# Two gated cross-attention blocks on one core: normalisation on ScalarE, and the next batch's input turned ahead of the last down product

## The chip, the core and the metric

The kernel runs on one core of a Trainium2 chip. The core has five engines that run side by side and meet at semaphores: TensorE (PE, matrix products and transposes; PEld is its weight load), VectorE (DVE), ScalarE (ACT), GpSimd (POOL) and SyncE (SP, which only issues DMAs here). SBUF is the on-chip memory, PSUM the eight banks into which TensorE writes. The metric is the device time of one launch in microseconds; lower is better. Before the change it is 1383.75 us, the median of 3 runs from 1377.93 to 1384.61.

## The reference, cut to what matters

The program works on 4 batches of 512 tokens with 256 features. A first part (cross-attention, a quantised linear map, a second attention with 16 heads) gives `x3` and, normalised, the input of the second part. That second part is the one touched here: two layers of

```python
h = shift_token(x)                       # second half of the features from the token before
q, k, v = split(h @ wqkv); q, k = l2norm(q) * qs, l2norm(k) * ksc; q, k = rotary_xpos(q, k)
x = x + local_attention(q, k, v) @ wo    # 8 heads of 64, windows of 128 tokens, two windows seen
h = shift_token(x)
h = (h - mean) / sqrt(var + 1e-5) * lg + lb
a, g = split(h @ w1 + b1); x = x + (a * gelu(g)) @ w2 + b2
```

for each of the 4 batches, and at the end `x3 + tanh(g) * x`.

## The kernel before

Everything is written by hand, engine by engine, with named semaphores (`Signal`). A matrix product in full precision is made of three products of split values: each operand has a `_hi` part (rounded, written by ScalarE or VectorE) and a `_lo` part (the rest, by VectorE or GpSimd), and lines 1538 to 1540 issue hi x hi, lo x hi and hi x lo.

Phase A (to about 600 us) is the first part and the attention of the first batch of the second. Phase B is what the change touches. It is a loop of eight iterations (`loop_b`, line 541): iteration i makes the attention of item i and the FFN of item i - 1, where items 0 to 3 are the batches in layer 0 and 4 to 7 the same in layer 1; the last has FFN alone. Some iterations are written out (those in which weights of the next layer are loaded), others run in a hardware loop.

In an iteration the order of the steps of each engine is a list, `sequence_b`; each engine has handlers for some of the steps and skips the others. An attention step is ("a", name, tile), an FFN step ("f", name, ...). There are 4 tiles of 128 tokens. The steps that matter:

- ("a", "yt"): SyncE loads the item's input `y_in`; TensorE turns it (8 transposes, line 1552) into banks 0 and 1; ScalarE writes `hT_hi`, VectorE `hT_lo`.
- ("f", "wo"): TensorE projects the last tile of the item before out (12 products), VectorE adds it to `r1`. ("f", "ln"), ("f", "sh"): statistics of `r1`, exchanged between the halves (shifted by a token) by small TensorE products; GpSimd makes `frstd` of them (lines 749 and 751).
- ("a", "q", t): TensorE makes q, k (12 products) and values (6) of tile t; ScalarE squares q and k and copies the values; VectorE sums the squares (line 1339), multiplies by the rotary tables (`roped`, `rotated`) and, in ("a", "sum", t), adds them into `qk`. GpSimd makes the inverse norms (`rnorm`, line 813) and multiplies `qk` by them (line 825). Below, q0 to q3 stand for the products of the four tiles. From q2 on TensorE waits until `rotated` of two tiles before is done, since they share banks.
- ("f", "hn"): `hn = (r1 - mean) * frstd`, eight instructions of 128x128 on VectorE (line 1473), and `first`, the normalised zero, for the token ahead of the first. ("f", "ft"): TensorE turns `hn` (a first product of `first`, then two groups of 4 transposes), ScalarE and VectorE split it into `fT`.
- ("a", "tt", t): TensorE turns `qk` of tile t; ScalarE copies `qT`, VectorE `kT`.
- Then four windows with scores, maximum (VectorE), exponential (ScalarE), the division (GpSimd), transposes and value products, with the FFN's gate and up products laid between; at the end ("f", "down", 0) and ("f", "down", 1), 36 products each, of which VectorE adds the result to `r2`; in ("f", "store") ScalarE issues the store, in layer 1 after VectorE has made the output of it (line 1510).

SyncE runs ahead: its only limits are the semaphores it waits for. It issues `y_in` of the next item once the squares of the present one are summed, since `squares` lies in the same place.

## Time and profile before

| | |
|---|---|
| runs, median (lowest to highest) | 1383.75 us (1377.93 to 1384.61) |
| profiled execution: time, span | 1372.22 us, 1370.4 us |
| TensorE busy | 1115.7 us, 81% |
| VectorE busy | 867.5 us, 63% |
| ScalarE busy | 597.6 us, 44% |
| GpSimd busy | 453.9 us, 33% |
| mean granted TensorE clock | 0.883 of full speed |

The durations come from the one profiled execution, whose span runs from its first to its last instruction. Busy times overlap, so they don't add up to the span; what counts is the chain of waits. Times in a row of the timeline are the start from the span's begin and the length; in square brackets stands how long the engine was idle before it and for whom.

### The profile page before, as it was taken

To read this page: it belongs to the slowest core of one execution; us is meant where nothing else is said; L and a number is where in the kernel's file an instruction comes from. 1 tells how busy PE (TensorE), PEld (TensorE's weight loads), DVE (VectorE), ACT (ScalarE), POOL (GpSimd) and SP (SyncE) were. 2 spreads that over 40 slices of the span, in tenths; PEclk is the share of its full clock that TensorE was granted. 3 is DMA by queue.
4 is the path that set the end of the run, shared out by engine and by line. 5 is a ranking of instruction groups with operands and counts; after the bars stand their busy time and mean duration, and the time that the engine had idled before them with its cause. 6 is when DMAs were issued, how large, how long until landed. Compare 5 with 4: busy or idle time off the path is not lost.

```text
span 1370.4 us, 19139 instructions
## 1 busy us (share of the span) xinstructions
PE 1115.7 (81%) x6618; PEld 796.7 (58%) x6618; DVE 867.5 (63%) x2238; ACT 597.6 (44%) x1275; POOL 453.9 (33%) x347
## 2 busy tenths in 40 slices
PE   5558889889988789877878897897978887887867
PEld 4445445545444443566666685675776676675756
DVE  3646776776786675449538558568538548548643
ACT  3213455455464447523623634635533624624611
POOL 2320220320221211207416517426407517427512
PEclk8868899799796887969999999998979999999978
DMA  3032023113132100110000001000110100000000
GB/s 119 12 69 44 13 56 58 43 44 52 36 109 47 39 32 17 62 55 13 19 17 1 31 17 55 23 32 20 47 55 0 47 17 23 23 15 31 0 31 16
DMA packets 25950, 49.27 MB, mean 36 GB/s; under 512 B 6288, under 2 KB 17040, under 8 KB 25872
## 3 DMA queue, kind: packets, MB, share of 16 engines
q1 hardware_dynamic: 18960, 39.88, 11.2%
q10 hardware_dynamic: 6912, 8.39, 1.8%
q8 instruction: 44, 0.72, 0.2%
q14 instruction: 34, 0.28, 0.1%
HBM read 27.02 MB, written 8.39 MB: 26 GB/s over the span
## 4 chain that ended last, share of the span: by engine, by line
PE 54%; DVE 21%; ACT 9%; issue 7%; POOL 4%; SPq 1%; DMA 1%; ACTq 0%; DVEq 0%; POOLq 0%
PE bank L1538 11%; PE bank L1539 9%; PE bank L1540 9%; PE bank L1787 4%; PE bank L1552 4%; PE bank L1676 4%; PE bank L1709 4%; PE bank L1777 3%; DVE nmax L1278 3%; PE bank L1769 2%; ACT prob L1029 2%; DVE sumsq L1339 2%; POOL rnorm L813 1%; DVE roped L1344 1%; DVE rotated L1355 1%
## 5 line engine op out<-in xcount | busy, mean ns | idle before, releaser
L1278 DVE TENSOR_REDUCE nmax<-bank 128x1 f32<-128x512 f32 x256 | 167.9, 682 | 47.5 <-PE bank L1676 46.9
L977 ACT ACTIVATE p<-bank 128x512 f32<-128x512 f32 x256 | 146.1, 595 | 106.6 <-PE bank L1696 104.2
L813 POOL TENSOR_TENSOR rnorm<-sumsq_f,half_neg 128x16 f32<-128x16 f32 x32 | 92.9, 2902 | 276.9 <-DVE sumsq_f L1350 276.9
L831 POOL TENSOR_TENSOR prob<-prob,erec 128x512 f32<-128x512 f32 (+1 forms) x128 | 121.7, 953 | 165.7 <-DVE erec L1398 163.6
L1676 PE MATMUL bank<-kstack,qstack 48*128 48x512 f32 x256 | 125.4, 538 | 50.5 <-DVE nmax L1278 34.0
L1676 PEld LDWEIGHTS bank<-kstack,qstack 48*128 48x128 f32 x256 | 48.7, 206 | 139.9 <-DVE nmax L1278 87.0
L1696 PE MATMUL bank<-qstack,kstack 50*128 50x512 f32 x256 | 127.1, 540 | 0.6 <-ACT p L977 0.6
L1538 PE MATMUL bank<-wqkv_hi,hT_hi 128*128 128x512 f32 x192 | 88.6, 461 | 43.4 <-DVE hT_lo L1108 21.5
L749 POOL TENSOR_TENSOR vareps<-meanvar,ln_eps 128x4 f32<-128x4 f32 x16 | 3.2, 199 | 289.1 <-DVE meanvar L1117 289.1
L1538 PE MATMUL bank<-fT_hi,w_hi 128*128 128x512 f32 x192 | 86.2, 449 | 11.9 <-DVE gelu L1493 10.4
L1777 PE MATMUL bank<-identx,prob 128*128 128x128 f32 x448 | 65.2, 285 | 32.6 <-ACT probT L2004 18.8
L1539 PE MATMUL bank<-wqkv_lo,hT_hi 128*128 128x512 f32 x192 | 84.3, 439 | 0.0
L1540 PE MATMUL bank<-wqkv_hi,hT_lo 128*128 128x512 f32 x192 | 83.9, 437 | 0.0
L1709 PE MATMUL bank<-p,v 128*32 128x512 f32 x512 | 82.8, 724 | 0.0
L1777 PEld LDWEIGHTS bank<-identx,prob 128*128 128x128 f32 x448 | 48.9, 143 | 55.0 <-issue 34.3
L1539 PE MATMUL bank<-fT_lo,w_hi 128*128 128x512 f32 x192 | 80.0, 417 | 0.0
L1540 PE MATMUL bank<-fT_hi,w_lo 128*128 128x512 f32 x192 | 79.6, 415 | 0.0
L1029 ACT ACTIVATE prob<-roped,nmax 128x256 f32<-128x256 f32 (+1 forms) x128 | 60.2, 472 | 37.2 <-DVE nmax L1390 37.1
L854 POOL TENSOR_TENSOR hidT_lo<-gelu,hidT_hi 128x512 fp32r<-128x512 f32 x48 | 61.6, 1284 | 44.7 <-DVE hidT_hi L1496 44.7
L1769 PE MATMUL bank<-kT,qT 64*128 64x256 f32 (+1 forms) x512 | 67.4, 378 | 10.3 <-DVE rotated L1355 5.2
L1538 PEld LDWEIGHTS bank<-wqkv_hi,hT_hi 128*128 128x128 f32 x192 | 41.8, 218 | 57.7 <-DVE rotated L1355 21.8
L1029 ACT ACTIVATE prob<-rotated,nmax 128x256 f32<-128x256 f32 (+1 forms) x128 | 60.3, 473 | 29.9 <-DVE nmax L1390 28.1
(259 smaller groups left out, 2913.0 us busy)
## 6 DMA issues: line engine op xcount, KB each, us to landing
kstack<-kpT_hi SPq DMA_DIRECT2D x64, 64.0 KB, 2.3
qstack<-qpT_hi SPq DMA_DIRECT2D x64, 64.0 KB, 2.3
y_in<-stream SPq DMA_DIRECT2D x8, 512.0 KB, 4.8
r<-stream SPq DMA_DIRECT2D x8, 512.0 KB, 3.2
wqkv_raw<-in_wqkv SPq DMA_DIRECT2D x2, 1536.0 KB, 7.7
w_raw<-in_w SPq DMA_DIRECT2D x2, 1536.0 KB, 6.5
xb<-in_x ACTq DMA_DIRECT2D x4, 512.0 KB, 3.8
cb<-in_ctx ACTq DMA_DIRECT2D x4, 512.0 KB, 5.0
```

Source lines behind the costliest of these rows:

```text
L813: pool.tensor_tensor(rnorm[:], sumsq_f[:], half_neg[:], ALU.pow).then_inc(rnorm_done.sem, 1)
L831: pool.tensor_tensor(prob[:, c, :, lo:], prob[:, c, :, lo:], erec[:, n, :].unsqueeze(2).to_broadcast([P, 2, 2 * P - lo]), ALU.mult).then_i ...
L977: act.activation(p1[:, n % XRING, (k % XG) * SEQ:(k % XG + 1) * SEQ], bank[:, 5 + k % 2, :], ACT.Exp).then_inc(p1_done.sem, 1)
L1029: last = act.activation(prob[:, c, i, lo:], masked[c][:, i, lo:], ACT.Exp, bias=nmax[:, n, i:i + 1], scale=-1.0, accum_out=esum[:, n, i:i ...
L1278: dve.tensor_reduce(nmax1[:, qt, col:col + 1], bank[:, 3 + i % 2, :], X_AXIS, ALU.max, negate=True).then_inc(nmax1_done.sem, 1)
L1538: pe.matmul(out, lh, rh, start=start and k == 0, stop=False)
L1539: pe.matmul(out, lh, rl, start=False, stop=False)
L1540: last = pe.matmul(out, ll, rh, start=False, stop=stop and k == n - 1)
L1676: pe.matmul(bank[:, 3 + i % 2, :], qstack[rows, g, jj, tile_of(qt)], kstack[rows, g, jj, :], start=True, stop=True).then_inc(s1_psum.sem, 1)
L1696: pe.matmul(bank[:, 5 + k % 2, :], kstack[rows, g, jj, tile_of(kt)], qstack[rows, g, jj, :], start=True, stop=True).then_inc(s1T_psum.sem, 1)
L1709: last = pe.matmul(bank[32 * j:32 * j + XV, 2, :], v1[:, it % 2, kt, 8 * (j // 2) + 2 * g + j % 2, :], p1[:, (XH * it + n) % XRING, j * SE ...
L1777: last = pe.transpose(bank[:, first_bank + c % 2, tile_of(2 * i + k)], prob[:, c, i, tile_of(k)], ident)
```

## The change

The step that turns the input becomes ("n", "yt"), where `n` is the item of the next iteration (`after`). On TensorE, ScalarE and VectorE it stands ahead of ("f", "down", 1), the last down product; on SyncE, where it is the load, ahead of the first window. The first item of the loop is turned before the loop. The last iteration with attention is written out behind the loop, as it turns nothing.

The normalisation is made by ScalarE as `frstd * r1 + nmr`, with `nmr = -mean * frstd`: VectorE makes `nmean` (minus the mean), GpSimd one more product, `nmr`, behind `frstd`; `first` is its element 0. ("f", "hn") stands behind ("a", "q", 1) now. The copies of `kT` for tiles 0 and 1 go from VectorE to ScalarE (`tt_copies`). In the diff `f_sh` is GpSimd's, the added `f_hn` ScalarE's, the removed one VectorE's, and the last piece but one stands in TensorE's `f_ft`.

```diff
 def sequence_b(engine):
-    third = [("a", "q", 2), ("f", "ft")]
-    if engine in ("dve", "act"):
-        third.reverse()
...
-    seq = [("a", "yt"), ("f", "wo"), ("f", "ln"), ("a", "q", 0), ("f", "sh"), ("a", "sum", 0), ("f", "hn"), ("a", "q", 1), ("a", "sum", 1), ("wo",), *third,
-           *fourth, ("f", "res"), ("a", "tt", 1), ("f", "gate", 0), ("f", "gate", 1), ("a", "sum", 3)]
+    seq = [("f", "wo"), ("f", "ln"), ("a", "q", 0), ("f", "sh"), ("a", "sum", 0), ("a", "q", 1), ("f", "hn"), ("a", "sum", 1), ("wo",)]
     if engine == "pe":
+        seq += [("a", "q", 2), ("f", "ft"), ("a", "q", 3), ("a", "tt", 0)]
+    elif engine == "act":
+        seq += [("f", "ft"), ("a", "q", 2), ("a", "tt", 0), ("a", "q", 3)]
+    elif engine == "dve":
+        seq += [("f", "ft"), ("a", "q", 2), ("a", "tt", 0), ("a", "sum", 2), ("a", "q", 3)]
...
+    if engine == "sp":
+        seq.append(("n", "yt"))
     window(0, {1: [("f", "up", 0)], 2: [("f", "up", 1)]})
...
-                ("wqkv",), ("a", "pv", 3), ("f", "down", 1), ("w1",), ("w2",), ("f", "store")])
+                ("wqkv",), ("a", "pv", 3), ("n", "yt"), ("f", "down", 1), ("w1",), ("w2",), ("f", "store")])
...
+def after(att):
+    return None if att is None or isinstance(att, int) and att == 2 * BATCH - 1 else att + 1
...
-            with eng.Fori(BATCH + 1, 2 * BATCH) as b:
+            with eng.Fori(BATCH + 1, last) as b:
                 emit(b, b - 1, 1)
+            emit(last, last - 1, 1)
...
                 def f_sh(it):
                     pool.wait_ge(f_meanvar.sem, f_meanvar.at(it, 1))
                     reciprocal_root(f_vareps, f_rstd, it, 1, fmeanvar[:].rearrange("p a t c -> p (a t) c")[:, :, 1], fvareps[:], frstd[:], 2 * TT)
+                    pool.wait_ge(nmean_done.sem, nmean_done.at(it, 1))
+                    pool.wait_ge(f_rstd.sem, f_rstd.at(it, 1))
+                    pool.tensor_tensor(nmr[:], nmean[:], frstd[:], ALU.mult).then_inc(f_rstd.sem, 1)
...
+                def f_hn(it):
+                    act.wait_ge(f_rstd.sem, f_rstd.at(it, 2))
+                    for j in range(KD):
+                        for t in range(TT):
+                            n = j * TT + t
+                            last = act.activation(hn[:, t, j * P:(j + 1) * P], r1[:, t, j * P:(j + 1) * P], ACT.Identity,
+                                                  bias=nmr[:, n:n + 1], scale=frstd[:, n:n + 1])
+                        last.then_inc(hn_done.sem, 1)
...
+                def tt_copies(it, t):
+                    a_tt(it, t)
+                    if t < 2:
+                        act.wait_ge(kT_psum.sem, kT_psum.at(it, t + 1))
+                        act.activation(kT[:, :, t * P:(t + 1) * P], bank[:, 6, :].rearrange("p (k n) -> p k n", k=KI), ACT.Copy).then_inc(kT_done.sem, 1)
...
-                def f_hn(it):
-                    dve.wait_ge(f_rstd.sem, f_rstd.at(it, 1))
-                    for j in range(KD):
-                        for t in range(TT):
-                            last = dve.tensor_scalar(hn[:, t, j * P:(j + 1) * P], r1[:, t, j * P:(j + 1) * P], fmeanvar[:, j, t, 0:1],
-                                                     frstd[:, j * TT + t:j * TT + t + 1], ALU.subtract, ALU.mult)
-                        last.then_inc(hn_done.sem, 1)
...
+                    dve.wait_ge(f_meanvar.sem, f_meanvar.at(it, 1))
+                    dve.tensor_scalar(nmean[:], fmeanvar[:].rearrange("p a t c -> p (a t) c")[:, :, 0], -1.0, None, ALU.mult).then_inc(nmean_done.sem, 1)
...
                         if j == 0:
-                            pe.wait_ge(first_done.sem, first_done.at(it, 1))
-                            pe.matmul(bank[:, 5, 0:1], ones_row[:], first[:], start=True, stop=True).then_inc(first_psum.sem, 1)
+                            pe.wait_ge(f_rstd.sem, f_rstd.at(it, 2))
+                            pe.matmul(bank[:, 5, 0:1], ones_row[:], nmr[0:1, 0:1], start=True, stop=True).then_inc(first_psum.sem, 1)
...
+                a_yt(1)
                 loop_b(pe, emit)
```

What this does to the order of VectorE at the end of an iteration (`COMPARE_AND_BRANCH` ends the body of the loop). Before:

```order
L1108 TENSOR_TENSOR oT_lo<-bank,oT_hi 128x512
L1502 TENSOR_TENSOR r<-bank,r 128x512
L544 REGISTER_ALU
L544 COMPARE_AND_BRANCH
L1108 TENSOR_TENSOR hT_lo<-bank,hT_hi 128x512 x2
L1414 TENSOR_TENSOR r<-bank,r 128x256
```

and in the changed kernel, at the same place:

```order
L1139 TENSOR_TENSOR oT_lo<-bank,oT_hi 128x512
L1139 TENSOR_TENSOR hT_lo<-bank,hT_hi 128x512 x2
L1524 TENSOR_TENSOR r<-bank,r 128x512
L557 REGISTER_ALU
L557 COMPARE_AND_BRANCH
L1445 TENSOR_TENSOR r<-bank,r 128x256
```

The split of the turned input stands ahead of the addition of the last down product (line 1502, now 1524) instead of behind it. TensorE's transposes of `y_in` and ScalarE's `hT_hi` move in the same way.

VectorE between the statistics of `r1` and the second tile's `qk`, before:

```order
L1466 BN_AGGR fmeanvar<-fstats 128x2 x8
L1374 TENSOR_TENSOR qk<-roped,rotated 128x1024
L1473 TENSOR_SCALAR hn<-r,fmeanvar,frstd 128x128 x4
L1477 SCALAR_TENSOR_TENSOR first<-fmeanvar,frstd 1x1
L1473 TENSOR_SCALAR hn<-r,fmeanvar,frstd 128x128 x4
L1339 TENSOR_REDUCE sumsq<-squares 128x16
L1344 TENSOR_TENSOR roped<-bank,rope_c 128x1024
L1350 TENSOR_SCALAR sumsq_f<-sumsq 128x16
L1355 TENSOR_TENSOR rotated<-bank,rope_s 128x16x32 x2
L1374 TENSOR_TENSOR qk<-roped,rotated 128x1024
```

and now:

```order
L1497 BN_AGGR fmeanvar<-fstats 128x2 x8
L1500 TENSOR_SCALAR nmean<-fmeanvar 128x8
L1405 TENSOR_TENSOR qk<-roped,rotated 128x1024
L1370 TENSOR_REDUCE sumsq<-squares 128x16
L1375 TENSOR_TENSOR roped<-bank,rope_c 128x1024
L1381 TENSOR_SCALAR sumsq_f<-sumsq 128x16
L1386 TENSOR_TENSOR rotated<-bank,rope_s 128x16x32 x2
L1405 TENSOR_TENSOR qk<-roped,rotated 128x1024
```

Nothing of the normalisation but `nmean` stands between the two tiles any more.

ScalarE from the second tile's squares to the second `qT`, before:

```order
L1007 ACTIVATE squares<-bank 128x1024
L1012 ACTIVATE val<-bank 128x512
L869 ACTIVATE fT_hi<-bank 128x512 x2
L1007 ACTIVATE squares<-bank 128x1024
L1012 ACTIVATE val<-bank 128x512
L1020 ACTIVATE qT<-bank 128x4x128
L1007 ACTIVATE squares<-bank 128x1024
L1012 ACTIVATE val<-bank 128x512
L1020 ACTIVATE qT<-bank 128x4x128
```

and now:

```order
L1022 ACTIVATE squares<-bank 128x1024
L1027 ACTIVATE val<-bank 128x512
L1091 ACTIVATE hn<-r,nmr,frstd 128x128 x8
L884 ACTIVATE fT_hi<-bank 128x512 x2
L1022 ACTIVATE squares<-bank 128x1024
L1027 ACTIVATE val<-bank 128x512
L1035 ACTIVATE qT<-bank 128x4x128
L1120 ACTIVATE kT<-bank 128x4x128
L1022 ACTIVATE squares<-bank 128x1024
L1027 ACTIVATE val<-bank 128x512
L1035 ACTIVATE qT<-bank 128x4x128
L1120 ACTIVATE kT<-bank 128x4x128
```

The eight `hn` stand ahead of the split of their turned form, and each of the first two `qT` is followed by its `kT`.

## Rows read from the trace of the kernel before

**Rows 1.** The page's chain of work that ended last, by engine.

```profile
PE 54%; DVE 21%; ACT 9%; issue 7%; POOL 4%; SPq 1%; DMA 1%; ACTq 0%; DVEq 0%; POOLq 0%
```

**Rows 2.** Stretches: length, busy time (instructions) of PE, PEld, DVE, ACT, POOL, clock, DMA.

```profile
813.00:910.10 97.10, 82.12 (x555) 67.01 (x555) 67.22 (x194) 46.80 (x106) 46.22 (x33) 0.96 0.09 34
```

**Rows 3.** Groups by form, second half: busy us, mean ns, idle before, for whom.

```profile
L1538 PE MATMUL bank<-wqkv_hi,hT_hi 128*128 128x512 f32 x168 | 76.8, 457 | 41.6 <-DVE hT_lo L1108 21.5 <-DVE rotated L1355 20.1
```

**Rows 4.** Timeline of TensorE where an iteration begins: start, length, instruction, [idle before].

```profile
809.57 1.04 PE L1552 MATMUL bank<-identx,y_in 128*128 128x128 f32 x8
...
813.04 0.50 PE L1538 MATMUL bank<-wqkv_hi,hT_hi 128*128 128x512 f32 x1 [1.01 <-DVE hT_lo L1108]
```

**Rows 5.** Timeline of TensorE: first products of the other iterations, and one turn.

```profile
714.94 0.50 PE L1538 MATMUL bank<-wqkv_hi,hT_hi 128*128 128x512 f32 x1 [0.91 <-DVE hT_lo L1108]
...
910.08 0.47 PE L1538 MATMUL bank<-wqkv_hi,hT_hi 128*128 128x512 f32 x1 [1.17 <-DVE hT_lo L1108]
...
1010.60 1.97 PE L1552 MATMUL bank<-identx,y_in 128*128 128x128 f32 x8 [0.60 <-DMA y_in<-stream]
...
1021.03 0.79 PE L1538 MATMUL bank<-wqkv_hi,hT_hi 128*128 128x512 f32 x1 [5.90 <-DVE hT_lo L1108]
...
1122.79 0.80 PE L1538 MATMUL bank<-wqkv_hi,hT_hi 128*128 128x512 f32 x1 [2.91 <-DVE hT_lo L1108]
...
1222.47 0.50 PE L1538 MATMUL bank<-wqkv_hi,hT_hi 128*128 128x512 f32 x1 [2.87 <-DVE hT_lo L1108]
```

**Rows 6.** Timeline of TensorE, same iteration as rows 4, to the first scores.

```profile
826.30 0.40 PE L1540 MATMUL bank<-wqkv_hi,hT_lo 128*128 128x512 f32 x1
...
827.80 1.31 PE L1552 MATMUL bank<-identx,hn 128*128 128x128 f32 x8
831.98 0.69 PE L1538 MATMUL bank<-wqkv_hi,hT_hi 128*128 128x512 f32 x1 [2.87 <-DVE rotated L1355]
...
837.85 1.03 PE L1552 MATMUL bank<-identx,qk 128*128 128x128 f32 x8
...
844.42 0.72 PE L1769 MATMUL bank<-kT,qT 64*128 64x128 f32 x8 [0.78 <-DVE rotated L1355]
```

**Rows 7.** Timeline of VectorE in that iteration.

```profile
811.70 1.29 DVE L1108 TENSOR_TENSOR hT_lo<-bank,hT_hi 128x512 fp32r<-128x512 f32 x2 [1.23 <-ACT hT_hi L869]
...
824.63 2.69 DVE L1473 TENSOR_SCALAR hn<-r,fmeanvar,frstd 128x128 f32<-128x128 f32 x4 [1.81 <-POOL frstd L751]
...
830.66 1.27 DVE L1355 TENSOR_TENSOR rotated<-bank,rope_s 128x512 f32<-128x512 f32 x2
...
840.66 1.21 DVE L1339 TENSOR_REDUCE sumsq<-squares 128x16 f32<-128x1024 f32 x1
...
842.99 1.28 DVE L1355 TENSOR_TENSOR rotated<-bank,rope_s 128x512 f32<-128x512 f32 x2
```

**Rows 8.** Timeline of GpSimd in that iteration.

```profile
822.57 0.30 POOL L749 TENSOR_TENSOR fvareps<-fmeanvar,ln_eps 128x8 f32<-128x8 f32 x1
822.95 1.64 POOL L751 TENSOR_TENSOR frstd<-fvareps,half_neg 128x8 f32<-128x8 f32 x1
824.55 1.90 POOL L825 TENSOR_TENSOR qk<-qk,rnorm 128x1024 f32<-128x1024 f32 x1
```

**Rows 9.** Timeline of VectorE where the layer changes.

```profile
1020.89 0.41 DVE L1414 TENSOR_TENSOR r<-bank,r 128x256 f32<-128x256 f32 x1
```

**Rows 10.** Groups by form of ScalarE: busy us, mean ns of one.

```profile
L1081 ACT ACTIVATE gelu<-bank,b 128x512 f32<-128x512 f32 x48 | 31.8, 686 | 15.8 <-PE bank L1540 13.7 <-POOL hidT_lo L854 1.9
...
L1020 ACT ACTIVATE qT<-bank 128x512 f32<-128x512 f32 x32 | 19.1, 597 | 77.3 <-PE bank L1552 77.3
...
L1029 ACT ACTIVATE prob<-roped,nmax 128x128 f32<-128x128 f32 x32 | 12.5, 391 | 5.8 <-DVE nmax L1390 5.8
```

**Rows 11.** Timelines of VectorE and TensorE in the last iteration.

```profile
1325.19 3.13 DVE L1473 TENSOR_SCALAR hn<-r,fmeanvar,frstd 128x128 f32<-128x128 f32 x4 [2.04 <-POOL frstd L751]
...
1328.52 0.55 PE L1962 MATMUL bank<-first,ones_row 1*128 1x1 f32 x2 [6.42 <-DVE first L1477]
```

More of the change, by code:

```diff
@@ L362, in build @@
         frstd = at(123168, "frstd", [P, 2 * TT])
-        first = at(123200, "first", [1, 1])
+        nmr = at(123200, "nmr", [P, 2 * TT])
+        nmean = at(53888, "nmean", [P, 2 * TT])
         ones_row = at(123232, "ones_row", [1, P])
@@ L682, in a_yt @@
                 def a_yt(it):
-                    if isinstance(it, int) and it == 1:
-                        return
                     sp.wait_ge(sumsq_done.sem, sumsq_done.at(it, 0))
@@ L716, in emit @@
                 def emit(att, ffn, layer, **weights):
-                    handlers = {("a", "yt"): a_yt, ("f", "res"): lambda it: f_res(it, att, layer),
+                    handlers = {("n", "yt"): a_yt, ("f", "res"): lambda it: f_res(it, att, layer),
                                 ("wqkv",): w_wqkv, ("wo",): w_wo, ("w1",): w_w1, ("w2",): w_w2}
-                    run_steps(SEQ_B["sp"], handlers, a=att, f=ffn, **weights)
+                    run_steps(SEQ_B["sp"], handlers, a=att, f=ffn, n=after(att), **weights)
                 loop_b(sp, emit)
@@ L858, in emit @@
                     handlers = {("a", "q"): a_q, ("a", "sum"): a_sum, ("a", "rec"): a_rec, ("f", "sh"): f_sh, ("f", "res"): lambda it: f_res(it, layer), ("f", "up"): f_up}
-                    run_steps(SEQ_B["pool"], handlers, a=att, f=ffn, **weights)
+                    run_steps(SEQ_B["pool"], handlers, a=att, f=ffn, n=after(att), **weights)
                 pool.wait_ge(resid_stored.sem, resid_stored.at(BATCH, 0))
@@ L1097, in emit @@
                     handlers[("w2_0",)] = lambda ly: split_weight("w2", ly)
-                    run_steps(SEQ_B["act"], handlers, a=att, f=ffn, **weights)
+                    run_steps(SEQ_B["act"], handlers, a=att, f=ffn, n=after(att), **weights)
+                a_yt(1)
                 loop_b(act, emit)
@@ L1519, in emit @@
                     handlers[("w2_0",)] = lambda ly: split_weight("w2", ly)
-                    run_steps(SEQ_B["dve"], handlers, a=att, f=ffn, **weights)
+                    run_steps(SEQ_B["dve"], handlers, a=att, f=ffn, n=after(att), **weights)
                     if "wqkv" in weights:
@@ L1527, in _ @@
                 dve.wait_ge(zeros_set.sem, 1)
+                a_yt(1)
                 loop_b(dve, emit)
@@ L1995, in emit @@
                                 ("f", "down"): lambda it, tp: f_down(it, tp, layer), ("w1",): w_w1}
-                    run_steps(SEQ_B["pe"], handlers, a=att, f=ffn, **weights)
+                    run_steps(SEQ_B["pe"], handlers, a=att, f=ffn, n=after(att), **weights)
+                a_yt(1)
                 loop_b(pe, emit)
```

24 lines of the change are left out of this document (12 added, 12 removed).

## The prediction

> **What bounds the kernel now.** I read the page's chain first: TensorE holds 54% of the path and VectorE 21% [rows 1]. So TensorE is to be followed, and the question is for whom it waits. The second half (8 iterations, of which 7 hold attention for one batch and the FFN of the one before) repeats almost to the hundredth; the stretches view shows for one of them 97.1 us with TensorE busy 82, VectorE 67, ScalarE 47 [rows 2]. ScalarE has the room. The groups by line then name two waits at the products with `wqkv`: 21.5 us for VectorE's `hT_lo` and 20.1 us for its `rotated` [rows 3]. The change aims at both, so I read TensorE's order of time around each.
>
> First wait, the start of an iteration: the turn of `y_in` stands after the last down product (809.57), ScalarE and VectorE must split its result, and q0, the first q/k product, starts at 813.04 after 1.01 us idle [rows 4]. The other five starts lost 0.91, 1.17, 5.90, 2.91 and 2.87 us [rows 5]. Second wait, in every iteration: after the turn of `hn`, q3 idles 2.87 us for `rotated` [rows 6]; 20.1 / 2.87 makes that all seven. VectorE is late there because its eight normalising instructions stand ahead of q1's rotation, and the first four of them take 2.69 us [rows 7], while GpSimd runs its 1.90 us product over `qk` from 824.55 on [rows 8].
>
> **The change, part one: the turn of y.** Removed: the idle in [rows 4, 5]. The turn itself (0.8 us of TensorE) only moves ahead of the last down product, whose 4.4 us then hide both splits (VectorE's takes 1.29 [rows 7], ScalarE's a little less). `y_in` is there: SyncE issues its load in the middle of the iteration before, as it did; only at the change of layer does the load leave its place behind the two large weight loads, which removes the 0.60 us of 1010.60 [rows 5] too. Behind q0 the value products still wait for VectorE's addition to `r1`; that starts when the output product ends, while the q/k products run 2.8 us, so it is covered. Five ordinary starts: 0.91 + 1.01 + 1.17 + 2.91 + 2.87 = 8.9 us. The start at 1122.79 also ran at the lower of TensorE's two clock levels, 1.2 instead of 2.4 GHz (first product 0.80 us against 0.50 [rows 5]); I count 1 us for that. At the change of layer VectorE is busy splitting weights until 1019.7, and its addition to `r1` comes at 1020.89 [rows 9]. There the q/k products can go ahead of it but the value products can't: 0.4 of the wait, 2.8 of products and some 1.3 at the lower level are saved, 4.5 in all; bounds 1.5 (the value products start it all again) and 7.
>
> **Part two: normalisation on ScalarE.** Worked on the iteration that starts at 813.04, which I let start at the same moment.
> - `frstd` ends at 824.59 [rows 8]. A third GpSimd instruction on 128x8 follows (the first such takes 0.30): 824.95. VectorE adds one small instruction for minus the mean, 0.16, ready long before.
> - Eight ScalarE instructions on 128x128 with two per-partition operands: not in the trace. The nearest row is the 128x128 exponential with one, 391 ns; what a second costs I estimate by gelu (686, one) less a plain copy (597, none), 89 ns [rows 10]. Bounds 0.39 and 0.48 each, 3.1 to 3.8 for eight; I take 3.2, nearest the row. The first four are ready at 826.6, all at 828.15.
> - No table load is added: the switches between gelu and exponential stay where they were. If each iteration needed one, it would be 1.3 us.
> - TensorE ends q2 at 826.6 [rows 6], turns the first half, waits for the second and ends at 828.9. `rotated` is no obstacle: without `hn` q1's 3.6 us of VectorE work runs straight on and ends about 826.5. q3 starts at 828.9 instead of 831.98, 3.1 earlier.
> - q3 took 5.87 us (831.98 to 837.85), because it began at the lower level after the idle (0.69 us the first [rows 6]); at 0.23 each, as q0 to q2 ran, the 18 take 4.15. Its end moves from 837.85 to 833.05, 4.8 earlier.
> - The copies of `kT` for the first two tiles are now ScalarE's, behind those of `qT` (0.60 each). Turn of tile 0 at 833.5, `qT` to 834.1, `kT` to 834.6, squares of q3 1.0 more: 835.55. VectorE then needs 3.6 for q3, as from 840.66 to 844.27 [rows 7]: 839.15. The first score product comes 0.15 later, 839.3 instead of 844.42 [rows 6].
> That is 5.1 earlier. VectorE saves another 0.6 there, as its second `kT` copy is gone too; the windows behind are bound now by one, now by the other. I take 5.2 an iteration, 36.4 for seven; bounds 3.1 (the start of q3 alone) and 5.9.
>
> What could spoil it is a new collision on VectorE: the small floor over `sumsq` now falls into GpSimd's `qk` product. Bounds: 0, and 1.7 us, the stall that `hn` shows. With 1.7 `rotated` would end at 828.2, still before 828.9, and 0.6 would come through behind it. I take 0.
> The Trainium skill (SBUF — State Buffer, Who interferes with whom) has VectorE's tensor_scalar and GpSimd exclude each other for a whole instruction, and ScalarE never wait. By that rule the stall at `hn` goes, as assumed, but the floor, a tensor_scalar too, inherits it: 0.6 less in each iteration, and 1335 instead of 1331.
>
> **The last iteration**, FFN alone, has the normalisation on the path: 3.13 us for the first four on VectorE, from 1325.19, and TensorE waits until 1328.52 [rows 11]. On ScalarE from 1325.5 all eight are done at 1328.75, against 1329.4: 1 us gained, with the half that waits.
>
> **Sum.** 36.4 + 8.9 + 1 + 4.5 + 1 = 51.8 us off the profiled execution's 1372.22 (span 1370.4): 1320.4. The median of the runs is 1383.75, 0.84% above that execution; scaled alike, 1383.75 - 52.2 = 1331.5.
>
> **Rivals.**
> - ScalarE eats the gain of part two. If one normalising instruction takes 0.85 us rather than 0.4, all eight end at 831.7 and q3 starts at 832.4, no earlier than now; only part one and the 0.6 of `kT` remain, 14.4 + 4 = 18 us: 1365. For it: the same work is 331 ns on VectorE, and ScalarE does fT, squares, values and both copies in order behind it. Against: the 391 ns row. Chance 0.13.
>   The Trainium skill (ScalarE: Activation LUTs, Rules for kernel authors) would keep additions and multiplications on VectorE; this rival is what that rule would make of the time.
> - Part one gives nothing, since another wait takes its place: the value products of q0 wait for `r1`, for which VectorE, in the last layer, first finishes the output (1.28 us). Then 14.4 falls away: 1346. Against: that work ends about when the output product does. The case that the turn isn't really ahead, because `y_in` comes late, has the same price; the load has some 50 us, so I give both 0.10.
> - Slower: the stall moves with the instruction. If each of the eight on ScalarE stands as long as VectorE's longest (2.35 us), they end at 843.8, q3 starts at 844.5, 12.5 later than now, seven times: 87 less 14 is 73 us more, 1457. It decides from where the eight take more than 10.5 us, 1.3 each (2 us an iteration use up part one). For it: one row of VectorE only; against: ScalarE's own rows beside GpSimd work are as short as alone. Chance 0.03.
> - It doesn't matter at all, because the windows behind set the pace: 1383. Against: the first window starts with products that wait for q3's rotation. Chance 0.02.
>
> **How the numbers follow.** Forecast 1331.5 with 0.72, its own range 1318 (5.9 an iteration, 7 at the change of layer, a median as low as the fastest run) to 1345 (3.8, 1.5). The range to be given reaches into the second and first rivals, 1316 to 1352, and leaves out about 0.18. A measurement here tells 0.5%, 7 us. Forecast and the first two rivals are faster by more: 0.95; no change 0.02; slower 0.03.
>
> **What would show it.** In the changed kernel's profile: no idle for `hT_lo` at q0; the turn of `y_in` ahead of the last 36 down products; eight ScalarE `hn` at about 0.4 us; q3 some 15.9 us behind q0 instead of 18.9, without a wait for `rotated`; the first score 26.3 behind q0 instead of 31.4; iterations of some 91 us instead of 97 to 98. It is wrong if q3 waits as long for the turn of `hn` as it did for `rotated`, if a table load stands at `hn`, or if idle of the same size turns up in the windows.

## The result, and the profile after

The changed kernel takes 1314.63 us (median of 4 runs, 1313.99 to 1317.8) against 1380.84 for the kernel before (4 runs, three of which are those that stand ahead of the prediction): a ratio of 0.9531, interval 0.9484 to 0.9579. Measured a second time it came to 1322.77 (6 runs, 1307.26 to 1326.53) against 1371.85: 0.9631, interval 0.9584 to 0.9679. These are two readings of one kernel, and their intervals don't touch. In the profiled executions the difference lies ahead of the loop, in phase A, which the change doesn't touch. Stretches of the two profiled executions from the start to the first q0 (length; busy time of PE, PEld, DVE, ACT, POOL; clock), first that of the first measurement:

```profile
0.00:604.00 604.00, 480.23 (x2534) 282.30 (x2538) 391.73 (x860) 270.15 (x528) 118.24 (x107) 0.85 0.21 50
```

And that of the second:

```profile
0.00:618.00 618.00, 501.61 (x2538) 292.64 (x2538) 391.71 (x860) 270.89 (x528) 118.41 (x107) 0.80 0.21 49
```

VectorE did the same work in the same time; TensorE's granted clock was 0.85 in the one and 0.80 in the other, and the stretch 14 us longer. In the fourteen profiles of this study it lasts from 598.5 to 618.5 us, at a clock of 0.85 in the shortest three and 0.80 to 0.82 in the longest three. So kernels are compared below by their **loop**: from the start of the first q0 product to the end of the span. The two executions of the changed kernel have loops of 1312.2 - 604.01 = 708.2 and 1324.5 - 618.11 = 706.4 us; the kernel before, whose own loop was 1370.4 - 608.88 = 761.5, was also run twice (below). The change is worth 53 to 55 us there; the prediction's sum was 51.8.

The page's chain by engine, for [rows 1]; VectorE's share fell from 21% to 16%:

```profile
PE 55%; DVE 16%; ACT 12%; POOL 7%; issue 5%; SPq 1%; DMA 1%; POOLq 0%; ACTq 0%; DVEq 0%
```

The stretch of the iteration that [rows 2] show, now 90.7 us instead of 97.1:

```profile
792.90:883.60 90.70, 81.00 (x556) 66.57 (x555) 62.59 (x182) 50.73 (x116) 46.70 (x34) 0.96 0.10 36
```

The group of [rows 3], second half. Of 41.6 us of waiting 10.0 are left, 6.9 of which belong to the very first q0:

```profile
L1561 PE MATMUL bank<-wqkv_hi,hT_hi 128*128 128x512 f32 x168 | 70.5, 420 | 10.0 <-DVE hT_lo L1139 6.9 <-DVE r L1445 3.1
```

TensorE's timeline of that iteration (start, length, instruction, [idle before]), for [rows 4, 6]. The turn of `y_in` stands ahead of the last down product (787.08), q0 follows the output product without idle, and q3 starts 15.73 us behind it, waiting only 0.22 and 0.57 for `hn`. The first score comes 26.64 behind q0, where it was 31.38:

```profile
786.23 1.09 PE L1575 MATMUL bank<-identx,y_in 128*128 128x128 f32 x8
787.08 0.36 PE L1561 MATMUL bank<-w_hi,hidT_hi 128*128 128x256 f32 x1
...
792.89 0.40 PE L1561 MATMUL bank<-wqkv_hi,hT_hi 128*128 128x512 f32 x1
...
806.67 0.38 PE L1985 MATMUL bank<-nmr,ones_row 1*128 1x1 f32 x2 [0.22 <-ACT hn L1091]
...
808.20 0.66 PE L1575 MATMUL bank<-identx,hn 128*128 128x128 f32 x4 [0.57 <-ACT hn L1091]
808.62 0.48 PE L1561 MATMUL bank<-wqkv_hi,hT_hi 128*128 128x512 f32 x1
...
812.89 1.03 PE L1575 MATMUL bank<-identx,qk 128*128 128x128 f32 x8
814.75 1.06 PE L1575 MATMUL bank<-identx,qk 128*128 128x128 f32 x8 [0.83 <-ACT kT L1120]
...
819.53 0.72 PE L1792 MATMUL bank<-kT,qT 64*128 64x128 f32 x8 [0.89 <-DVE rotated L1386]
...
833.32 1.09 PE L1800 MATMUL bank<-identx,prob 128*128 128x128 f32 x4 [3.25 <-ACT probT L2028]
```

ScalarE's timeline at the normalisation. Eight `hn` take 3.18 us, and the squares of q2 follow at 809.39:

```profile
804.97 3.18 ACT L1091 ACTIVATE hn<-r,nmr,frstd 128x128 f32<-128x128 f32 x8 [2.05 <-POOL nmr L859]
...
809.39 1.02 ACT L1022 ACTIVATE squares<-bank 128x1024 f32<-128x1024 f32 x1
```

GpSimd's, for [rows 8]. The product over `qk` begins just as `hn` does, and ScalarE is not held up by it:

```profile
804.73 0.20 POOL L859 TENSOR_TENSOR nmr<-nmean,frstd 128x8 f32<-128x8 f32 x1
804.89 1.91 POOL L837 TENSOR_TENSOR qk<-qk,rnorm 128x1024 f32<-128x1024 f32 x1
```

VectorE's, for [rows 7]. The stall that `hn` had is now the floor's, 1.84 us, where the floor takes 0.17 at q0 and q2 and 0.36 at q3:

```profile
799.20 0.17 DVE L1381 TENSOR_SCALAR sumsq_f<-sumsq 128x16 f32<-128x16 f32 x1
...
804.99 1.84 DVE L1381 TENSOR_SCALAR sumsq_f<-sumsq 128x16 f32<-128x16 f32 x1
806.74 1.28 DVE L1386 TENSOR_TENSOR rotated<-bank,rope_s 128x512 f32<-128x512 f32 x2
```

### The profile page after: what moved, and what is told of

It is laid out like the page before. It is cut to its first block, busy times and chain, and to the rows that moved or that the text cites. A ratio compares the mean times of both kernels' runs of the same rounds, so it can differ in the third digit from the quotient of the medians.

```text
span 1312.2 us, 19023 instructions
## 1 busy us (share of the span) xinstructions
PE 1091.4 (83%) x6614; PEld 784.9 (60%) x6618; DVE 836.4 (64%) x2160; ACT 627.4 (48%) x1353; POOL 457.3 (35%) x355
## 4 chain that ended last, share of the span: by engine, by line
PE 55%; DVE 16%; ACT 12%; POOL 7%; issue 5%; SPq 1%; DMA 1%; POOLq 0%; ACTq 0%; DVEq 0%
PE bank L1561 10%; PE bank L1562 9%; PE bank L1563 9%; PE bank L1810 5%; PE bank L1575 5%; PE bank L1732 4%; PE bank L1699 4%; DVE nmax L1309 3%; PE bank L1800 3%; POOL rnorm L825 2%; PE bank L1792 2%; ACT prob L1044 2%; SPq L621 1%; PE bank L1652 1%; ACT L1044 1%
## 5 line engine op out<-in xcount | busy, mean ns | idle before, releaser
L1699 PE MATMUL bank<-kstack,qstack 48*128 48x512 f32 x256 | 122.5, 525 | 54.4 <-DVE nmax L1309 38.7
L1719 PE MATMUL bank<-qstack,kstack 50*128 50x512 f32 x256 | 123.9, 525 | 0.6 <-ACT p L992 0.6
L1800 PE MATMUL bank<-identx,prob 128*128 128x128 f32 x448 | 67.8, 290 | 36.4 <-ACT probT L2028 21.6
L1561 PE MATMUL bank<-wqkv_hi,hT_hi 128*128 128x512 f32 x192 | 82.2, 428 | 12.2 <-DVE hT_lo L1139 6.9
L1732 PE MATMUL bank<-p,v 128*32 128x512 f32 x512 | 79.5, 697 | 0.0
L1562 PE MATMUL bank<-wqkv_lo,hT_hi 128*128 128x512 f32 x192 | 79.3, 413 | 0.0
L1563 PE MATMUL bank<-wqkv_hi,hT_lo 128*128 128x512 f32 x192 | 79.0, 412 | 0.0
L1022 ACT ACTIVATE squares<-bank 128x1024 f32<-128x1024 f32 x32 | 32.8, 1026 | 85.9 <-PE bank L1563 85.9
```

The lines of the kernel that those rows point to most:

```text
L1561: pe.matmul(out, lh, rh, start=start and k == 0, stop=False)
L1562: pe.matmul(out, lh, rl, start=False, stop=False)
L1563: last = pe.matmul(out, ll, rh, start=False, stop=stop and k == n - 1)
L1699: pe.matmul(bank[:, 3 + i % 2, :], qstack[rows, g, jj, tile_of(qt)], kstack[rows, g, jj, :], start=True, stop=True).then_inc(s1_psum.sem, 1)
L1719: pe.matmul(bank[:, 5 + k % 2, :], kstack[rows, g, jj, tile_of(kt)], qstack[rows, g, jj, :], start=True, stop=True).then_inc(s1T_psum.sem, 1)
L1732: last = pe.matmul(bank[32 * j:32 * j + XV, 2, :], v1[:, it % 2, kt, 8 * (j // 2) + 2 * g + j % 2, :], p1[:, (XH * it + n) % XRING, j * SE ...
```

## The experiments

All times are in us. First q0 and span are read from each profile; loop is their difference. The table has all runs; they are told one by one behind it.

| kernel | first q0 | span | loop | ratio to the kernel before (interval) |
|---|---|---|---|---|
| before | 608.88 | 1370.4 | 761.5 | |
| before, again | 614.63 | 1376.5 | 761.9 | 1.0033 (0.9999 to 1.0068) |
| changed | 604.01 | 1312.2 | 708.2 | 0.9531 (0.9484 to 0.9579) |
| changed, again | 618.11 | 1324.5 | 706.4 | 0.9631 (0.9584 to 0.9679) |
| e1: turn of y alone | 614.99 | 1359.0 | 744.0 | 0.9863 (0.9823 to 0.9902) |
| e2: normalisation alone | 610.59 | 1334.0 | 723.4 | 0.9759 (0.9690 to 0.9827) |
| e3: hn on VectorE, new place | 618.46 | 1348.2 | 729.7 | 0.9735 (0.9675 to 0.9796) |
| e9: as e3, floor later | 607.94 | 1325.7 | 717.8 | 0.9667 (0.9608 to 0.9725) |
| e4: floor later | 608.99 | 1315.2 | 706.2 | 0.9570 (0.9527 to 0.9614) |
| e5: kT copies on VectorE | 601.54 | 1320.8 | 719.3 | 0.9696 (0.9654 to 0.9737) |
| e6: b2 added later | 598.52 | 1296.1 | 697.6 | 0.9529 (0.9493 to 0.9564) |
| e7: last output product early | 607.18 | 1315.2 | 708.0 | 0.9551 (0.9489 to 0.9612) |
| e8: e4, e6, e7, and w1 early | 605.40 | 1301.5 | 696.1 | 0.9492 (0.9450 to 0.9534) |
| e10: e8, statistics early | 605.14 | 1301.8 | 696.7 | 0.9505 (0.9445 to 0.9564) |

**The yardstick: both kernels again.** No edit.

> The changed kernel itself, unchanged, as the measure for the runs beside it and for how much one execution differs from the next. Theory (its gain is in the code behind the first 600 us, and not in the clock that one execution was granted): a ratio of 0.951 to 0.957 to the kernel before, and 89.5 to 90.8 us for an ordinary iteration again, with the first score 26.6 us behind q0. Rival (a part of the measured gain, some 5 us, came from a better clock in the first 600 us of the profiled execution): a ratio of 0.956 to 0.962.

> The kernel before itself, unchanged. In the profiles so far the code ahead of the loop, the same in all of them, ended between 598.5 and 618.5 us, while the loop of the changed kernel took 708.2 and 706.4 us in two executions. Theory (executions differ by the clock in the first 600 us; the loop repeats): from the first q0 to the end 759 to 764 us again, as against 761.5 in the first profile. Rival (the loop's time differs from execution to execution just as much): below 755 or above 768.

The loops are 706.4 and 761.9, within 2 us of the first executions, while the first q0 moved by 14 and 6 us. So the loop repeats to 2 us, and two loops that differ by less are taken as equal below; whole times of the same kernel differed by up to 1% with the clock ahead of it. The rival for the changed kernel (a ratio of 0.956 to 0.962) was nearer than the theory, and even it was passed.

**e1: only the turn of y** (the kernel before, with the sequence, `after` and the calls before the loop as in the change).

```diff
-    seq = [("a", "yt"), ("f", "wo"), ("f", "ln"), ("a", "q", 0), ...
+    seq = [("f", "wo"), ("f", "ln"), ("a", "q", 0), ...
-                ("wqkv",), ("a", "pv", 3), ("f", "down", 1), ...
+                ("wqkv",), ("a", "pv", 3), ("n", "yt"), ("f", "down", 1), ...
```

> The kernel before with the turn of y alone moved ahead of the last down product; normalisation and kT copies stay on VectorE. Theory (the two parts are independent, each removes its own wait): five ordinary starts give 8.9 us, the start at the lower clock 1, the change of layer 1.5 to 4.5; together 11 to 15 us, a ratio of 0.989 to 0.992 to the kernel before; q0 no longer waits for hT_lo, and q3 still waits some 2.9 us for rotated. Rival (the time at q0 is set by VectorE's addition to r1, the turn was only the last of several): under 3 us, 0.998 or more, and the value products of q0 wait in its place in every iteration.

The loop is 17.5 us shorter, somewhat more than the 11 to 15 expected. Its group of the q/k products, second half:

```profile
L1549 PE MATMUL bank<-wqkv_hi,hT_hi 128*128 128x512 f32 x168 | 73.2, 436 | 31.3 <-DVE rotated L1365 20.0 <-DVE hT_lo L1118 6.7 <-DVE r L1424 4.5
```

Of [rows 3]'s two waits `rotated` stays, whole; `hT_lo` keeps only the first start. The third entry is the value products at the change of layer, which now wait for `r1`, once and not in every iteration: the rival is out. From the first score of the fourth to that of the fifth iteration it took 108.9 instead of 113.0, so the change of layer alone is worth 4.1.

**e2: only part two** (the changed kernel with ("a", "yt") back at the start of the sequence).

```diff
-    seq = [("f", "wo"), ("f", "ln"), ("a", "q", 0), ...
+    seq = [("a", "yt"), ("f", "wo"), ("f", "ln"), ("a", "q", 0), ...
-                ("wqkv",), ("a", "pv", 3), ("n", "yt"), ("f", "down", 1), ...
+                ("wqkv",), ("a", "pv", 3), ("f", "down", 1), ...
```

> The changed kernel with the turn of y back at its old place; hn and two kT copies on ScalarE. Theory: the first score comes 4.7 us earlier behind q0 in each of seven iterations, 33 us, a further 1.3 in some of the first windows and 1 to 3 in the last iteration; together 34 to 45 us, a ratio of 0.967 to 0.975; the wait for hT_lo at q0 stays at some 20 us. Rival (part two only works because the turn of y has made room at the start of the iteration): less than 25 us, above 0.982.

The loop is 38.1 shorter than before. From q0 to the first score the seven iterations take 33.6 less; from the last of these scores to the end it is another 2.9. `hT_lo` again costs 22.6. The two parts hardly touch each other: 17.5 + 38.1 = 55.6, both together 53.3 and 55.1.

**e3 and e9: order or engine?** In e3 the eight instructions are VectorE's again, at the new place behind q1's rotation.

```diff
-                def f_hn(it):
-                    act.wait_ge(f_rstd.sem, f_rstd.at(it, 2))
...
+                def f_hn(it):
+                    dve.wait_ge(f_rstd.sem, f_rstd.at(it, 2))
+                    for j in range(KD):
+                        for t in range(TT):
+                            last = dve.tensor_scalar(hn[:, t, j * P:(j + 1) * P], r1[:, t, j * P:(j + 1) * P], fmeanvar[:, j, t, 0:1],
+                                                     frstd[:, j * TT + t:j * TT + t + 1], ALU.subtract, ALU.mult)
```

> The changed kernel, but the eight normalising instructions are VectorE's again, at their new place behind the rotation of q1; all else stays. Theory A (the order on VectorE was the fault, and any place behind q1's rotation cures most of it): VectorE has 2.7 us more to do behind q1's rotation, which ends some 13 us behind q0; hn is done about 16 behind q0, q3 starts 17 instead of 15.7 behind q0, the first score 27.5 to 29.5 instead of 26.6; 6 to 20 us slower than the changed kernel, a ratio to the kernel before of 0.957 to 0.968. Theory B (what counts is that VectorE is rid of the work): part two's gain falls away whole, first score 31 behind q0, 33 us slower than the changed kernel, 0.977.

22 us slower than the changed kernel (mean loop 707.3): more than theory A, less than B. VectorE of e3:

```profile
829.72 1.84 DVE L1372 TENSOR_SCALAR sumsq_f<-sumsq 128x16 f32<-128x16 f32 x1
831.48 1.27 DVE L1377 TENSOR_TENSOR rotated<-bank,rope_s 128x512 f32<-128x512 f32 x2
832.68 2.12 DVE L1497 TENSOR_SCALAR hn<-r,fmeanvar,frstd 128x128 f32<-128x128 f32 x8
```

Behind GpSimd's product over `qk` all eight take 2.12 us, less than ScalarE's 3.18 and less than the first four before [rows 7]. GpSimd is not idle then; its inverse norms run through all eight, as long as ever, and hold none of them up:

```profile
831.71 2.90 POOL L825 TENSOR_TENSOR rnorm<-sumsq_f,half_neg 128x16 f32<-128x16 f32 x1 [0.17 <-DVE sumsq_f L1372]
```

What is late is what stands ahead of them, the floor among it. e9 therefore moves the floor too:

```diff
-                    floor_squares(it, t)
-                    rope_odd(it, t, b)
+                    if t == 1:
+                        rope_odd(it, t, b)
+                    floor_squares(it, t)
+                    if t != 1:
+                        rope_odd(it, t, b)
```

> The changed kernel with the normalisation on VectorE behind q1's rotation, as in e3_hn_vector, and the floor over the squares of q1 behind that rotation too, as in e4_floor_late. Theory (in e3 the floor's 1.84 us beside GpSimd's product stood ahead of hn on VectorE and so on the path; on ScalarE it is beside it): hn done 1.5 us earlier, TensorE waits about 1 us for it instead of 2.65, q3 16.5 and the first score 28.5 to 29 us behind q0; the loop takes 718 to 723 us instead of e3's 729.7. Rival (the stall only moves on to the next instruction of VectorE beside that product): loop within 2 us of 729.7.

VectorE of e9; the floor takes 0.65 now, and `hn` starts 13.85 behind q0 (799.71) instead of e3's 15.05 (817.63):

```profile
813.00 0.65 DVE L1372 TENSOR_SCALAR sumsq_f<-sumsq 128x16 f32<-128x16 f32 x1
813.56 2.13 DVE L1500 TENSOR_SCALAR hn<-r,fmeanvar,frstd 128x128 f32<-128x128 f32 x8
```

And TensorE's wait for it, 2.65 in e3:

```profile
814.72 0.38 PE L1987 MATMUL bank<-nmr,ones_row 1*128 1x1 f32 x2 [1.46 <-DVE hn L1500]
```

11.9 us come back, slightly more than the theory's 6.7 to 11.7: loop 717.8, q3 16.45 and the first score 27.4 behind q0. Against e1 (744.0, VectorE in the old order) this kernel is 26.2 us faster with `hn` still on VectorE, though its `kT` copies are on ScalarE as in the changed kernel. What ScalarE adds by taking `hn` itself is e9's 717.8 less e4's 706.2, 11.6 us. Of these 8.5 lie between q0 and the first score, summed over seven iterations, and 3.4 in the last iteration, where VectorE has `hn` beside GpSimd's addition of b2:

```profile
1279.87 4.13 DVE L1500 TENSOR_SCALAR hn<-r,fmeanvar,frstd 128x128 f32<-128x128 f32 x8 [2.19 <-POOL nmr L859]
```

**e4: the floor later**, with `hn` on ScalarE (the last diff, in the changed kernel).

> The changed kernel, but VectorE makes the floor over the squares of q1 (1.84 us beside GpSimd's product over qk, against 0.17 elsewhere) behind q1's rotation instead of ahead of it. Theory (the stall is hidden: VectorE then waits for the squares of q2 anyway): the floor takes 0.2 us, q3 and the first score stay 15.7 and 26.6 us behind q0, 0 to 2 us faster than the changed kernel. Rival (the stall comes through on the chain, as the page of the skill on who interferes with whom would have it for the time): 0.6 to 1.7 us in each of seven iterations, 4 to 12 us faster.

VectorE's floor over the squares of q1 in e4:

```profile
811.57 0.64 DVE L1381 TENSOR_SCALAR sumsq_f<-sumsq 128x16 f32<-128x16 f32 x1
```

0.2 and 2 us off the two loops of the changed kernel: all but hidden. In an ordinary iteration the first score comes 26.45 instead of 26.64 behind q0. The same edit was worth 11.9 us in e3. The stall is the same 1.84 us; what it costs depends on what stands behind it on VectorE, `hn` in e3 and here instructions that wait for ScalarE:

```profile
814.05 0.69 DVE L1139 TENSOR_TENSOR fT_lo<-bank,fT_hi 128x512 fp32r<-128x512 f32 x1 [0.46 <-ACT fT_hi L884]
...
815.83 1.22 DVE L1370 TENSOR_REDUCE sumsq<-squares 128x16 f32<-128x1024 f32 x1 [0.22 <-ACT squares L1022]
```

**e5: the kT copies back on VectorE.**

```diff
-                    if t < 2:
-                        act.wait_ge(kT_psum.sem, kT_psum.at(it, t + 1))
-                        act.activation(kT[:, :, t * P:(t + 1) * P], bank[:, 6, :].rearrange("p (k n) -> p k n", k=KI), ACT.Copy).then_inc(kT_done.sem, 1)
```

> The changed kernel with the kT copies of the first two tiles back on VectorE (0.68 us each), the normalisation still on ScalarE. Theory (VectorE is the engine behind q3, it goes from the sum of q2 to the squares of q3 without idle): the first score 0.5 to 0.7 later behind q0, the first maximum up to 0.7 more, 4 to 9 us slower than the changed kernel. Rival (the copies are beside the path, since the squares come later on ScalarE when it makes them): within 2 us.

12.0 slower (11.1 and 12.9 against the two executions of the changed kernel), more than expected, and in an ordinary iteration hardly any of it ahead of the first score (26.78 against 26.64). GpSimd of e5 in the first window, the addition of b2:

```profile
824.95 2.42 POOL L864 TENSOR_TENSOR r<-r,b 128x1024 f32<-128x1024 f32 x1
```

VectorE of e5, with the second copy and the first cast:

```profile
821.00 0.68 DVE L1407 COPY kT<-bank 128x512 f32<-128x512 f32 x1
...
825.34 2.31 DVE L1515 CAST hidT_hi<-gelu 128x512 fp32r<-128x512 f32 x1
```

TensorE of e5, two waits of the first window and the second:

```profile
828.86 0.50 PE L1558 MATMUL bank<-fT_hi,w_hi 128*128 128x512 f32 x1 [1.59 <-DVE gelu L1512]
...
836.38 1.09 PE L1797 MATMUL bank<-identx,prob 128*128 128x128 f32 x4 [2.67 <-ACT probT L2025]
```

The copy itself costs 0.6. But it makes VectorE's first cast start 0.4 behind GpSimd's addition of b2 instead of just ahead of it, and beside that addition the cast takes 2.31 instead of 0.43. The first window is 15.1 us long again (821.24 to 836.38), as in the kernel before (844.42 to 859.55); without the copy it is 13.8 (819.53 to 833.32). The changed kernel shows both cases by itself. Cast and addition in the iteration just named, and then in the sixth:

```profile
823.17 0.43 DVE L1518 CAST hidT_hi<-gelu 128x512 fp32r<-128x512 f32 x1
823.24 2.64 POOL L864 TENSOR_TENSOR r<-r,b 128x1024 f32<-128x1024 f32 x1
...
1111.76 2.68 DVE L1518 CAST hidT_hi<-gelu 128x512 fp32r<-128x512 f32 x1
1111.76 2.41 POOL L864 TENSOR_TENSOR r<-r,b 128x1024 f32<-128x1024 f32 x1
```

In five of the seven iterations of its first execution, and in four of its second, the cast starts less than 0.1 ahead, and the window takes 13.8; in the others it starts with the addition or up to 0.15 behind it, takes 2.51 to 2.68, and the window takes 15.1. In e5 the cast is behind in all seven. The windows make 6.0 and 4.6 of the 11.1 and 12.9 us. Another 2.5 lie in the last iteration, which has no `kT` copies: in ten of its last microseconds (1300 to 1310) the granted clock was 0.66, against 1.00 in the changed kernel (1294 to 1304). So 8.6 and 10.4 are left for the copies; what makes these more than the windows is not traced.

**e6: GpSimd's addition of b2 behind the first window.**

```diff
-    seq += [("f", "res"), ("a", "tt", 1), ...
+    res = [("f", "res")]
+    seq += ([] if engine == "pool" else res) + [("a", "tt", 1), ...
...
+    if engine == "pool":
+        seq += res
     seq.extend([("f", "gate", 2), ("f", "gate", 3)])
```

> The changed kernel, but GpSimd adds b2 to r1 (2.64 us, just ahead of the divisions of the first window) only behind the first window. Theory (this instruction holds up the first division and hidT_lo, and VectorE's cast beside it, and with them gelu, the second table load and the copy for which TensorE waits 3.25 us): the wait in the second window falls to some 2 us, 1.2 us less in each of seven iterations, and where the lower clock after it goes too another 1.2: 8 to 17 us faster than the changed kernel. Rival (the instruction collides with VectorE at its new place, or the wait is set by ScalarE's two table loads alone): within 2 us.

TensorE of e6 at the same wait:

```profile
824.92 0.66 PE L1803 MATMUL bank<-identx,prob 128*128 128x128 f32 x4 [2.29 <-ACT probT L2031]
```

The wait in the last row of the changed kernel's TensorE timeline falls from 3.25 to 2.29, ordinary iterations from 89.6 to 88.8, the loop by 9.7. The first window now takes 12.8 to 13.0 in all seven iterations: with the addition out of the way no cast there takes longer than 0.89. The theory holds, at the low end of its range.

**e7, e8 and e10: the change of layer.** In e7 the output product of the last tile goes to the end of its own iteration:

```diff
-                ("wqkv",), ("a", "pv", 3), ("n", "yt"), ("f", "down", 1), ("w1",), ("w2",), ("f", "store")])
+                ("wqkv",), ("a", "pv", 3), ("n", "yt"), ("f", "down", 1), ("a", "wo", 3), ("w1",), ("w2",), ("f", "store")])
```

> The changed kernel, with the output product of the last tile and its addition to r1 moved from the start of the next iteration to the end of its own, right behind the last down product and so ahead of the weight work at the change of layer. Theory (at the change of layer the value products of q0 wait 3.11 us because VectorE's addition stands behind the splitting of w1 and w2, and the lower clock of the first tiles follows from it): that wait goes, the change of layer is 3 to 6 us shorter, nothing else moves: 0.2 to 0.5% under the changed kernel, a ratio to the kernel before of 0.948 to 0.952. Rival (the whole start is bound by the weights' splitting on ScalarE and VectorE, squares and sums stand behind it anyway): q3 at the change of layer starts within 1 us of the 23.9 us behind q0 that the changed kernel shows, 0.953.

Nothing gained: loop 708.0, q3 there 24.75 behind q0. The changed kernel's wait there, TensorE:

```profile
990.18 0.80 PE L1561 MATMUL bank<-wqkv_hi,hT_hi 128*128 128x512 f32 x1 [3.11 <-DVE r L1445]
```

And e7's, the only long one left:

```profile
994.94 0.59 PE L1976 MATMUL bank<-fstats,identx 128*128 128x24 f32 x2 [5.64 <-DVE fstats L1484]
```

The rival holds: the wait moved to the statistics, which stand behind the same splitting of weights. e8 moves ("w1",) ahead of the last down product and takes in e4 and e6:

```diff
-                ... ("n", "yt"), ("f", "down", 1), ("a", "wo", 3), ("w1",), ("w2",), ("f", "store")])
+                ... ("n", "yt"), ("w1",), ("f", "down", 1), ("a", "wo", 3), ("w2",), ("f", "store")])
```

> The changed kernel with four further moves: GpSimd's addition of b2 behind the first window (e6_res_late), the floor of q1 behind its rotation (e4_floor_late), the output product of the last tile at the end of its own iteration (e7_wo_early), and at the change of layer the folding and splitting of w1 ahead of the last down product instead of behind it. Theory (at the change of layer VectorE and ScalarE split w1 while TensorE waits, first for the addition to r1, in e7 for the statistics; with the 48 small products ahead of the last down product the splitting runs beside it): the loop takes 688 to 694 us instead of the 697.6 of e6_res_late, the change of layer itself (first score of the fourth to first score of the fifth iteration) 96 to 101 us instead of 103.4; a ratio to the kernel before of 0.944 to 0.951. Rival (the splitting then stands ahead of the turned input on both engines and q0 waits for that): no faster than e6_res_late, 0.953 or more.

TensorE of e8 at the change of layer:

```profile
985.89 0.59 PE L1982 MATMUL bank<-fstats,identx 128*128 128x24 f32 x2 [3.62 <-DVE fstats L1490]
```

Loop 696.1 and change of layer 102.5 (first score to first score; 105.6 and 104.2 in the changed kernel, 103.4 in e6): both short of the theory, since ("f", "ln") still waits for w2's splitting. e10 puts it ahead of that (the diff is against e8, as e8's is against e7):

```diff
-    seq = [("f", "ln"), ("a", "q", 0), ...
+    seq = [("a", "q", 0), ...
-                ... ("a", "wo", 3), ("w2",), ("f", "store")])
+                ... ("a", "wo", 3), ("a", "ln"), ("w2",), ("f", "store")])
```

> e8_best, with the statistics over r1 on VectorE moved as well, from the start of the next iteration to behind the output product of the last tile, and so ahead of the splitting of w2. Theory (in e8 the one wait left at the change of layer is TensorE's 3.6 us for these statistics, which stand behind w2's splitting, and w2 itself is only loaded then): that wait goes, the change of layer (first score to first score) takes 97 to 100 us instead of 102.5, the loop 691 to 694 us instead of 696.1; ratio to the kernel before 0.944 to 0.950. Rival (the q1 products then wait for w2's splitting in another way, over ScalarE's squares and values of q0): loop 695 us or more.

The change of layer falls to 101.1, and the loop stays at 696.7. In the last layer the statistics now stand ahead of the output (1.27 us of VectorE), ScalarE issues the output's store later, and behind it in its queue the squares of q0 are late: in the sixth and seventh iterations the first score comes 29.7 and 27.8 behind q0 instead of e8's 26.5. e8 and e10 are equal within what the loop repeats to; they are the fastest kernels of the study, with 11 us of loop under the changed kernel, nearly all of it e6's.

## Why the prediction was right, and where it was not

The prediction gave 1331 us and a range of 1316 to 1352; the measured 1314.63 lies just below. The loop, which is what the sum was made for, was to be 761.5 - 51.8 = 709.7 and took 708.2 and 706.4. The missing part of the difference is that the base moved: the second ratio, on the median that the prediction started from, gives 0.9631 x 1383.75 = 1332.7, the first 1318.9. Scaling the median to one profiled execution as the last step of the sum assumed that executions differ alike everywhere; they differ in phase A.

- **Part one, five ordinary starts and one at the lower clock, 8.9 + 1.** e1 less its change of layer gives 17.5 - 4.1 = 13.4. The waits of 8.9 went as named; most of the rest, 3.5, lies between q0 and the first score, summed over the other six iterations (in the second 31.28 instead of 32.56). Of this the prediction had only the 1 us of one start.
- **Change of layer, 4.5.** 4.1 alone (e1); beside part two only 2.0 and 3.4 (e2's 107.6 against 105.6 and 104.2). Value products wait for VectorE's addition as the prediction worked out, and e7 showed that without this wait the statistics wait for the same splitting (5.64).
- **hn, 3.2 us on ScalarE:** 3.18. `nmr` took 0.20 instead of 0.30, but `fvareps` stretched to 0.54. The forecast positions 15.9 and 26.3 became 15.73 and 26.64, and q3 takes 4.27 (808.62 to 812.89), near the 4.15 at the full clock that the sum had, instead of 5.87.
- **The floor, taken at 0:** right to within 0.2 to 2 us in seven iterations (e4), and for the reason given: q3 doesn't wait for `rotated`. The prediction said that 0.6 would come through with the stall at 1.7; 0.19 did (26.64 against 26.45). The Trainium skill (SBUF — State Buffer, Who interferes with whom) had this stall right: a VectorE instruction in its two-port mode and GpSimd lock each other out for a whole instruction, and ScalarE is never made to wait. The trace agrees for the product over `qk` and the addition of b2 (floor 1.84, cast 2.31, and `hn` on ScalarE 3.18 beside either). It does not for the inverse norms: the eight `hn` that had been held up on VectorE by the product [rows 7, 8] ran in 2.12 beside `rnorm`, 2.90 us long (e3), and there the measurement decides. The price that the prediction took from it, 4 us, was not there, and e3 and e9 show where it would have been.
- **The kT copies, 0.6 an iteration "now by one, now by the other":** the term that was mis-sized. They are worth 8.6 and 10.4 us (e5 without its last iteration), some 1.4 an iteration, and 4.6 to 6.0 of it comes through the cast in the first window, of which the prediction had nothing. That the total of part two fits (36.4 + 1 forecast, 38.1 in e2) is in part luck: the first score came 4.74 instead of 5.1 earlier in an ordinary iteration, and the first window became shorter, by 1.3, only where the cast came ahead of the addition, in three of seven iterations of e2. The lower clock took back some of that: stretches of 8 us from the wait of 3.25 on, in the second and in the third iteration of the changed kernel (columns as in [rows 2]). TensorE idled 3.25 us ahead of both, and then ran a part of the stretch at the lower of its two levels, 1.2 instead of 2.4 GHz. The kernel before has 0.79 or 0.80 there in each iteration, behind its wait of 2.68; so only the third loses, 50.30 instead of 49.09 us from that wait's end to the next q0:

```profile
743.80:751.80 8.00, 8.00 (x45) 6.40 (x46) 5.99 (x21) 5.16 (x16) 5.79 (x6) 0.80 0.01 2
833.32:841.32 8.00, 8.00 (x41) 6.32 (x41) 4.84 (x19) 4.00 (x15) 5.30 (x5) 0.63 0.14 54
```

- **The last iteration, 1 us:** mis-sized too. From the start of the last down product ahead of it to the end it takes 55.9 (1256.31 to 1312.2) instead of 59.1 (1311.34 to 1370.4); 1.75 of these 3.2 lie between the statistics' first product and the first gate product (12.24 and 10.49), and 1.3 behind it, where the granted clock was 0.83 in ten microseconds (1351 to 1361) and is 1.00 now (1294 to 1304). In the first of these, for [rows 11], TensorE waits 5.13 instead of 6.42:

```profile
1271.42 0.58 PE L1985 MATMUL bank<-nmr,ones_row 1*128 1x1 f32 x2 [5.13 <-ACT hn L1091]
```

- **The rivals.** ScalarE as the bound: out, at 0.4 us an instruction. The rule of the Trainium skill (ScalarE: Activation LUTs, Rules for kernel authors) that keeps additions and multiplications on VectorE is half right here: the work is quicker there (2.12 against 3.18, e3), and the kernel still 11.6 us slower (e9 against e4). On VectorE `hn` starts 13.85 behind q0, after q1's rotation, and on ScalarE 12.08; q3 comes 0.7 and the first score 0.9 later, and in the last iteration the addition of b2 stretches it to 4.13. The stall that moves with the instruction: out for `hn`, true for the floor at almost no price. Its limit was also miscalculated: by the prediction's own rows q3 comes 2 us later than before when the eight take some 8.3 us, not 10.5; they took 3.18. A wait in the windows: the wait for `probT` grew from 2.68 to 3.25, since shorter waits of TensorE ahead of it went (1.22 for `gelu`, 0.36 and 0.37 for `nmax`) and the copy came only 1.34 earlier behind the first score; where the cast meets the addition it stays at 2.68 to 2.70.

What the prediction did not ask is how much of part two needs ScalarE at all. The new order, with the floor behind the rotation and the kT copies moved, already has 26 of the some 37 us.

## What to carry to other kernels

Look at what stands behind an instruction in its engine's queue before pricing a stall in it: the same 1.84 us cost 0.2 to 2 us or 12 us here. A move of a tenth of a microsecond on VectorE can decide on which side of a long GpSimd instruction the next one falls, so look for such pairs up to the end of the next stage, not only up to the wait that is removed. When executions differ, time the stretch that the change touches, and run the kernel before twice.

## What the runs showed of the hardware that was not expected

Phase A, the same work in all kernels, took 598.5 to 618.5 us, with the clock it was granted (0.85 to 0.80 in the two rows at the top), more than many an edit here is worth. A VectorE cast of 128x512 took 0.43 us when it started 0.07 ahead of a GpSimd addition over 128x1024, and 2.31 when it started 0.4 behind it. Eight 128x128 normalising instructions took 2.12 us on VectorE beside GpSimd's inverse norms over 128x16 (2.90), 4.13 beside the addition, 2.69 for the first four beside the product over 128x1024 [rows 7, 8], and 3.18 on ScalarE beside product or addition.
